# Scatters moved from the ordering and the attention layers to the relation products, and the last layers in one block

**Profiler page.** One profiled execution on the slowest core, in us unless ns is written; L12 is line 12 of the kernel. 1 busy time (PEld: TensorE's weight loads), 2 busy tenths in 40 slices (PEclk: granted clock), 3 DMA queues, 4 the chain that ended last, 5 costly groups with the idle time before them and its releaser, 6 DMA issues. The chain is left out here.

```text
span 4939.4 us, 63313 instructions
## 1 busy us (share of the span) xinstructions
PE 2643.8 (54%) x20860; PEld 2435.4 (49%) x20861; DVE 2246.4 (45%) x3184; ACT 610.4 (12%) x1251; POOL 3575.5 (72%) x3534
## 2 busy tenths in 40 slices
PE   3955236454646446464464643666663333466676
PEld 3842036354645446364463643366663333366666
DVE  6999358742786328862288722311114111131112
ACT  1817100110002100021100210200002000010001
POOL 7777777777777777777777776177773777567775
PEclk9959656785668666686565865755555555555555
DMA  1000033112421124211242212311122111211112
GB/s 38 4 2 2 2 89 114 48 54 51 126 89 52 53 50 133 85 52 53 48 142 77 78 52 45 117 51 53 53 52 41 53 53 53 42 54 52 53 53 49
DMA packets 161321, 292.19 MB, mean 59 GB/s; under 512 B 66770, under 2 KB 94940, under 8 KB 161116
## 3 DMA queue, kind: packets, MB, share of 16 engines
q0 software_dynamic: 109824, 199.76, 17.6%
q1 hardware_dynamic: 51292, 89.61, 5.3%
HBM read 263.10 MB, written 25.60 MB: 58 GB/s over the span
## 5 line engine op out<-in xcount | busy, mean ns | idle before, releaser
L1187 POOL DMA_INDIRECT held<-table,tsrc x1760 | 1758.4, 999 | 536.2 <-issue 535.3
L1244 PE MATMUL ps<-rows_of,member 128*125 128x128 f32 x2544 | 850.7, 467 | 675.1 <-DMA rows_of<-table,mark 325.9
L1244 PEld LDWEIGHTS ps<-rows_of,member 128*125 128x125 f32 x2544 | 635.8, 326 | 699.4 <-issue 699.3
L1244 PE MATMUL ps<-held,member 128*125 128x128 f32 x3520 | 611.5, 344 | 676.8 <-DVE held L1220 530.8
L1244 PEld LDWEIGHTS ps<-held,member 128*125 128x125 f32 x3520 | 560.1, 249 | 698.2 <-issue 698.2
L1547 PE MATMUL ps<-scores_src,y 125*128 125x100 bf16 x5376 | 447.0, 251 | 240.1 <-DVE y L1492 232.1
L1220 DVE TENSOR_TENSOR held<-held,ps 128x1024 f32<-128x1024 f32 (+2 forms) x228 | 269.0, 1180 | 663.2 <-DMA held<-table,tsrc 663.2
L1187 POOL DMA_INDIRECT rows_of<-table_rel,place_of x416 | 398.8, 959 | 222.9 <-issue 126.4
L1187 POOL DMA_INDIRECT rows_of<-table,tsrc x440 | 418.5, 951 | 189.1 <-issue 133.5
L1214 DVE TENSOR_TENSOR member<-group_of,ps 128x1000 f32<-128x1000 f16 (+1 forms) x108 | 124.9, 1158 | 914.4 <-PE ps L1247 462.2
L1187 POOL DMA_INDIRECT rows_of<-table,mark x416 | 393.0, 945 | 187.2 <-issue 126.5
(11 more groups left out here) (411 smaller groups left out, 3329.2 us busy)
## 6 DMA issues: line engine op xcount, KB each, us to landing
h<-place_list SPq DMA_DIRECT2D x112, 512.0 KB
held<-table,tsrc POOLq DMA_INDIRECT x1760, 2.5
table_rel<-stage SPq DMA_DIRECT2D x25, 512.0 KB, 2.6
rows_of<-table,tsrc POOLq DMA_INDIRECT x440
rows_of<-table_rel,place_of POOLq DMA_INDIRECT x416
rows_of<-table,mark POOLq DMA_INDIRECT x416
by_source<-pair,row_of POOLq DMA_INDIRECT x325
table<-h SPq DMA_DIRECT2D x24, 192.0 KB
```

Of the source, the lines that this page charges most:

```text
L1187: nc.gpsimd.indirect_dma_start(rows[n % slots][:, b * D:(b + 1) * D], None, table, bass.IndirectOffsetOnAxis(ap=index[:, i + b:i + b + 1], ...
L1244: last = nc.tensor.matmul(k.ps[0:L, bass.ds(to_acc[b], D)], one, rows[n % slots][:, b * D:(b + 1) * D], start=False, stop=False, skip_grou ...
```

**Timings so far.**

- median of 3 runs: 4936.03 us (4933.84 to 4937.59)
- profiled execution, own time: 4941.13 us
- its span: 4939.4 us
- mean granted clock of TensorE: 0.646

**Reference program.**

```python
x = layernorm(x + attention4(x, src, dst))          # four attention layers, 4 heads of 32
x = layernorm(x + relations(x, src, dst, edge_type_8))
x = layernorm(x + neighbours(x, src, dst))
x = layernorm(x + self_and_neighbours(x, src, dst))
# relations, the stage that the change rewrites most (row = src, col = dst)
W = einsum('rb,bio->rio', alpha, weight)             # 8 relations from 4 bases
h = einsum('ni,rio->rno', x, W)                      # x times 8 matrices: the relation products
agg = segment_sum(inv_deg[row] * h[edge_type, col], row)
out = layernorm(agg) * gamma + beta + bias + x @ weight_self_loop
```

**Modification.** Of the 400 scatters, 304 run in the ordering, 17 behind each of three attention layers, and 45 in the relation layer while the products are made; the list by source is then read back and taken apart there and no longer in the fourth attention sweep. In the relation layer the pads of `x` come ahead of those of the stage buffers, a product is evicted four trios behind its normalisation (two before), three PSUM areas hold products (two before), and four buffers hold turned rows. The four last programs share one block. In the first block, VectorE takes the last steps of `point` and the products for `a_wide`, and `heads_apart` and one memset move ahead of `group_points`.

```diff
-EARLY = 325
-LATER = (CE - EARLY) // 3
+EARLY = 304
+LATER = 17
 # ordering, first block
             pairs_vector(k, dve)
+            heads_by_column(k, dve)
+            last_point(k, dve)
...
-    scale(r, r, -2.0, 1.0)
-    join(z, z, r, ALU.mult)
-    for n, what in enumerate((x, y, z)):
-        ch(pool, nc.gpsimd.tensor_copy(k.point[:, :, n], what))
+    pool.sem_inc(k.pointed.sem, 1)
...
-    place(k, LP, CMID, G, 26, True, KS, k.sgroup, lambda pool: group_points(k, pool),
-          lambda pool: (heads_apart(k, pool), k.pool_step(pool, k.nc.gpsimd.memset(k.h_first[96:P, :, :], 0.0))))
+    place(k, LP, CMID, G, 26, True, KS, k.sgroup, lambda pool: (heads_apart(k, pool), group_points(k, pool)))
...
 # attention_gpsimd: LATER scatters behind each of the first three layers
     if i < 3:
         scatter(k, pool, k.late_row, k.late_pair, LATER * i, LATER * (i + 1))
-    else:
-        pool.wait_ge(k.scattered.sem, k.scattered.at(16 * CE))
...
 # prefetch_sync, fourth attention layer
-    sp.wait_ge(k.scattered.sem, k.scattered.at(16 * CE))
-    loads = [(k.sorted_pair, k.by_source.rearrange("(p c) v -> p c v", p=P)),
-             (k.w_base, p["L1_gnn_weight"].rearrange("b i o -> i b o")),
+    loads = [(k.w_base, p["L1_gnn_weight"].rearrange("b i o -> i b o")),
...
     if n == 20:
-        lists_by_source(k, dve)
+        dve.wait_ge(k.loaded.sem, k.loaded.at(16 * LOADED))
...
+LAG = 4
+def relations_gpsimd(k, pool):
+    nc.gpsimd.memset(k.eps[:, :], 1e-5).then_inc(k.pool_done.sem, 1)
+    pool.wait_ge(k.pool_done.sem, k.pool_done.at(1))
+    nc.gpsimd.memset(k.x[96:P, :, :], 0.0).then_inc(k.pool_done.sem, 1)
+    for n in range(stages):
+        pool.wait_ge(k.pool_done.sem, k.pool_done.at(2 + n))
+        nc.gpsimd.memset(k.stage[n][96:P, :], 0.0).then_inc(k.pool_done.sem, 1)
+    scatter(k, pool, k.late_row, k.late_pair, 3 * LATER, CE - EARLY)
+    pool.wait_ge(k.scattered.sem, k.scattered.at(16 * CE))
+    nc.gpsimd.dma_start(k.sorted_pair, k.by_source.rearrange("(p c) v -> p c v", p=P)).then_inc(k.sorted_in.sem, 16)
+    pool.wait_ge(k.by_source_known.sem, k.by_source_known.at(1))
+    for n in range(stages):
+        pool.wait_ge(k.tabled[n].sem, k.tabled[n].at(16 * len(range(n, G, stages))))
+    sweep_gpsimd(k, pool, k.rows, k.table_rel, k.skind, cuts(KS))
...
+# relations_vector
+    for q in range(1, TRIOS + LAG):
+        if q < TRIOS:
+            add(q)
+        if q <= TRIOS:
+            norm(q - 1)
+        if q == LAG:
+            dve.wait_ge(k.pool_done.sem, k.pool_done.at(2 + stages))
+        if q >= LAG:
+            evict(q - LAG)
+    lists_by_source(k, dve)
+    dve.sem_inc(k.by_source_known.sem, 1)
...
 def other_layers(k, out):
-    relations_layer(k)
-    neighbours_layer(k)
-    self_and_neighbours_layer(k)
-    result_of_layers(k, out)
+    with nc.Block() as block:
+        @block.gpsimd
+        def _(pool):
+            every_layer(pool, relations_gpsimd, neighbours_gpsimd, self_and_neighbours_gpsimd)
...
```

More of the change, by code:

```diff
@@ L190, in scatter, with place @@
             None).then_inc(k.scattered.sem, 16)
-def place(k, parts, cols, digits, width, padded, chunks, group_row, beside, between):
+def place(k, parts, cols, digits, width, padded, chunks, group_row, beside):
     nc = k.nc
@@ L918, in heads_apart, with heads_by_column @@
                                      base=0, pattern=[[-C, HEADS]], channel_multiplier=1))
-    ch(pool, nc.gpsimd.affine_select(out=k.own, in_=k.own, compare_op=ALU.is_ge, fill=0.0, base=C - 1,
-                                     pattern=[[C, HEADS]], channel_multiplier=-1))
-    pool.wait_ge(k.weights_in.sem, k.weights_in.at(16 * LOADS))
+    nc.gpsimd.affine_select(out=k.own, in_=k.own, compare_op=ALU.is_ge, fill=0.0, base=C - 1,
+                            pattern=[[C, HEADS]], channel_multiplier=-1).then_inc(k.pointed.sem, 1)
+    pool.wait_ge(k.pointed.sem, k.pointed.at(1))
+    ch(pool, nc.gpsimd.memset(k.h_first[96:P, :, :], 0.0))
+def heads_by_column(k, dve):
+    nc = k.nc
+    dve.wait_ge(k.pointed.sem, k.pointed.at(1))
+    dve.wait_ge(k.weights_in.sem, k.weights_in.at(16 * LOADS))
     for i in range(4):
         for n in range(2):
-            last = nc.gpsimd.tensor_scalar(k.a_wide[:, i, n, :], k.own, k.a_col[:, 2 * i + n:2 * i + n + 1], None,
+            last = nc.vector.tensor_scalar(k.a_wide[:, i, n, :], k.own, k.a_col[:, 2 * i + n:2 * i + n + 1], None,
                                            ALU.mult)
-    ch(pool, last)
+    k.dve_step(dve, last)
 def first_turned(k, q):
@@ new lines, in relation_halves @@
+def relation_halves(k, g):
+    at = 1024 * (1 + g % 3)
+    return [k.ps[0:L, at + 512 * n:at + 512 * (n + 1)] for n in range(2)]
+LAG = 4
+def relations_gpsimd(k, pool):
+    nc = k.nc
+    stages = len(k.stage)
+    nc.gpsimd.memset(k.eps[:, :], 1e-5).then_inc(k.pool_done.sem, 1)
[11 more added lines that the diff above has]
+    sweep_gpsimd(k, pool, k.rows, k.table_rel, k.skind, cuts(KS))
@@ new lines, in relations_sync, with relations_vector, attended, add @@
+def relations_sync(k, sp):
+    stages = len(k.stage)
+    table = k.table_rel.rearrange("(l g r) f -> l g (r f)", l=P, r=REL)
+    sp.wait_ge(k.pool_done.sem, k.pool_done.at(2 + stages))
+    for g in range(G):
+        sp.wait_ge(k.first_half.sem, k.first_half.at(g + 1))
+        sp.wait_ge(k.second_half.sem, k.second_half.at(g + 1))
+        sp.dma_start(table[:, g, :], k.stage[g % stages][:, :]).then_inc(k.tabled[g % stages].sem, 16)
+def relations_vector(k, dve):
+    nc, ch = k.nc, k.dve_step
+    stages = len(k.stage)
+    x, y, z, w = k.x[0:L, :, :], k.y[0:L, :, :], k.z[:, :, :], k.w[:, :, :]
+    def attended(q):
+        g = trio(q)
+        return nc.vector.tensor_tensor(
+            z[:, g, :].rearrange("p g (e c) -> p (g e) c", c=C),
+            k.ps[0:L, g.start * D:g.stop * D].rearrange("p (a c) -> p a c", c=C),
+            col(k.r100[:, g.start * HEADS:g.stop * HEADS], C), ALU.mult)
+    def add(q):
+        ch(dve, nc.vector.tensor_tensor(y[:, trio(q), :], y[:, trio(q), :], z[:, trio(q), :], ALU.add))
+        centre(k, dve, y, q)
+    def norm(q):
+        g = trio(q)
+        dve.wait_ge(k.rooted.sem, k.rooted.at(q + 1))
+        ch(dve, nc.vector.reciprocal(k.square_of[:, g], k.square_of[:, g]))
+        nc.vector.tensor_tensor(x[:, g, :], y[:, g, :], col(k.square_of[:, g], D), ALU.mult).then_inc(
+            k.normed.sem, 1)
+    def evict(q):
+        for n in range(trio_size(q)):
+            g = TRIO * q + n
+            dve.wait_ge(k.multiplied.sem, k.multiplied.at(g + q + 1))
+            if g >= stages:
+                dve.wait_ge(k.tabled[g % stages].sem, k.tabled[g % stages].at(16 * (g // stages)))
+            nc.vector.tensor_copy(k.stage[g % stages][0:L, 4 * D:], relation_halves(k, g)[1]).then_inc(
+                k.second_half.sem, 1)
+        dve.wait_ge(k.multiplied.sem, k.multiplied.at(trio(q).stop + q + 1))
+        nc.vector.tensor_copy(w[:, trio(q), :], result_in(k, 1, q).rearrange("p (g f) -> p g f", f=D)).then_inc(
+            k.taken.sem, 1)
+    total(k, lambda ins: ch(dve, ins))
+    ch(dve, attended(0))
+    add(0)
+    for q in range(1, TRIOS):
+        last = attended(q)
+    ch(dve, last)
+    dve.sem_inc(k.emptied.sem, 1)
+    dve.wait_ge(k.pool_done.sem, k.pool_done.at(2))
+    for q in range(1, TRIOS + LAG):
[9 more added lines that the diff above has]
+    dve.sem_inc(k.by_source_known.sem, 1)
+    dve.wait_ge(k.multiplied.sem, k.multiplied.at(G + TRIOS + 1))
+    for n in range(2):
+        ch(dve, nc.vector.tensor_copy(k.w_cat_t[:, n * D:(n + 1) * D], k.ps[:, 512 * n:512 * n + P]))
+    dve.sem_inc(k.taken.sem, 1)
+    ch(dve, nc.vector.tensor_tensor(k.beta[0:L, :], k.beta[0:L, :], k.bias1[0:L, :], ALU.add))
+    ch(dve, nc.vector.tensor_tensor(k.bias_l[0:L, :], k.bias_l[0:L, :], k.bias_r[0:L, :], ALU.add))
+    def beside(n):
+        if n == 10:
+            ch(dve, nc.vector.tensor_tensor(w, w, x, ALU.add))
+        if n == 14:
+            ch(dve, nc.vector.tensor_tensor(w, w, row(k.beta[0:L, :], G), ALU.add))
+    sweep_vector(k, dve, k.rows, k.sloc, cuts(KS), False, beside)
@@ new lines, in relations_scalar, with lift, evict @@
+def relations_scalar(k, act):
+    nc = k.nc
+    stages = len(k.stage)
+    y = k.y[0:L, :, :]
+    def lift(q):
+        act.wait_ge(k.turned.sem, k.turned.at(q + 1))
+        if q >= 4:
+            act.wait_ge(k.multiplied.sem, k.multiplied.at(trio(q - 4).stop + q - 3))
+        k.nc.scalar.copy(k.xt[q % 4][:, 0:L * trio_size(q)], turned_in(k, 0, q)).then_inc(k.lifted.sem, 1)
+    def evict(q):
+        for n in range(trio_size(q)):
+            g = TRIO * q + n
+            act.wait_ge(k.multiplied.sem, k.multiplied.at(g + q + 1))
+            if g >= stages:
+                act.wait_ge(k.tabled[g % stages].sem, k.tabled[g % stages].at(16 * (g // stages)))
+            nc.scalar.copy(k.stage[g % stages][0:L, 0:4 * D], relation_halves(k, g)[0]).then_inc(k.first_half.sem, 1)
```

(274 more changed lines are left out.)

463 lines of the change are left out of this document (76 added, 387 removed).

**Outcome.** Change in run time: -1.8%.

| | before | after |
|---|---|---|
| median | 4935.48 us (4 runs, 4933.84 to 4937.59) | 4849.89 us (4 runs, 4847.61 to 4851.04) |
| ratio | | 0.9823, 95% interval 0.9812 to 0.9835 |
| span of the profiled execution | 4939.4 us | 4849.3 us |
| mean granted clock of TensorE | 0.646 | 0.651 |

A forecast was written before the change was run, and what follows sets the result against it. GpSimd's gather and scatter instructions were taken to set the time almost everywhere the change acts. Gains of 31.3 + 34.5 + 16 + 8.5 + 4 = 94 us gave 4842 us, range 4824 to 4862 us.

The forecast's parts named there:

- Ordering: In the ordering stage, 21 fewer scatters at 1.49 us each save 31.3 us in full, since VectorE idles there.
- Layer boundaries: At three attention-layer boundaries, 17 scatters instead of 25 end about when the table lands: some 11.5 us each, 34.5 us.
- Relation layer: Before the relation layer's first gather, GpSimd's own 91 us chain, no longer the products, ends last: 16 us saved.
- One block: Around the last four programs, three boundaries lose their block, saving 2.8 us each, 8.5 us.
- Start of the ordering: Ahead of the first block's end, fewer GpSimd steps save an estimated 4 us.
- The rival: Relation layer: 8-byte scatters held up beside 512 KB stores, 3.8 us each, 104 us more, 4946 us; chance of slower 0.02.
- the milder one: Relation layer: VectorE's evictions slow GpSimd by some us; no chance of its own, slower overall 0.02.

**Why the forecast of 4842 us was right, and 8 us too low.**

The forecast was 4842 us, between 4824 and 4862; the changed kernel took 4849.9 us. The main cause of the gain is GpSimd's idle time in the relation layer. Before, GpSimd issued gathers and scatters without a pause almost everywhere, but waited 96.44 us there for the stores of the products (and 116.0 us ahead of the last two sweeps, which the change leaves alone). The change carries 45 of the 400 scatters, about 1.6 us each, from stretches that GpSimd paced into that wait. With the scatters put back where they were the changed kernel took 4895.9 us, and with the products made as before but the scatters moved it took 4852.8 us, against 4849.9 us for the whole change and 4935.5 us before. So of 85.6 us the scatters carry 46.0 us when taken away last and 64.3 us on top of the old products; the product pipeline carries 21.1 us alone and 2.9 us on top of the scatters. On top of the old products the 45 scatters were free: the first gather came 100.3 us behind the block's start without them and 100.8 us with them. Early pads, the new start and the single block remain: a kernel with these alone took 4917.0 us, some 18 us under the kernel before (7.1 us of it in the relation layer, 5.0 at the start, about 5 for the blocks).

The forecast said that GpSimd's instructions set the time and that the gain is a sum of five terms, 94 us. Term by term:

- **Ordering, forecast 31.3 us, 33.4 us measured.** The reason was right: VectorE's wait at the end of the ordering fell from 112 to 86 us and was not used up. The forecast priced each of 21 scatters at the 1.49 us of one undisturbed scatter; GpSimd also stalls for some 2 us at every 39th, and one such stall, at the 313th, fell away.
- **Layer boundaries, forecast 34.5 us, 28.9 us measured.** This is the step that failed most. The forecast took the table of the next layer to land about when 17 scatters end, 26.6 us behind the last gather, so that nobody would wait for it. It rested on the score loads, which wait for the same table and went out at 1260.58; that row gave only a latest moment. (Down from 39.0 us, that would have saved 12.4 us a boundary; the forecast wrote some 11.5, without a reason.) What sets the landing is VectorE's last copy into the table, in the kernel before:

```profile
1254.90 0.79 DVE L1385 COPY h<-ps 125x408 f32<-125x408 f32 x2 [0.34 <-PE ps L1431]
```

In the twelve boundaries with 17 scatters, of four kernels, the next gather starts 2.8 to 3.5 us behind the end of this copy. The copy ends 24.1 to 25.0 us behind the last gather in the kernel before, but 25.8 to 26.3 us in the changed kernel, so that the gap is 29.1 to 29.4 us and GpSimd waits 8.7 us in all for `table<-h`. In the three other kernels with 17 scatters the copy ends at 24.0 to 25.1 us and the gap is 26.8 to 28.1 us, much as forecast; in all that had 25 it was 38.6 to 39.2 us. By the means of four traces each, going from 25 to 17 scatters saves 32.6 us. The price was also checked the other way: with 24 scatters carried from the ordering to the boundaries the kernel took 4841.4 us, 8.5 us less, since 24 scatters are worth 37.5 us in the ordering and cost 29.0 us at the boundaries by the two kernels' traces.
- **Relation layer, forecast 16 us, 13.6 us measured.** The forecast was that GpSimd's own chain of pads, scatters, list and arithmetic would end last, at 91 us behind the block's start, and no longer the products; it ended last, at 93.8 us. Its scatters took 72.2 us instead of 67.1 us, most of the difference being one pause of 4.9 us where 0.30 us is usual; landing and reading back took 5.2 us where I had 7. With 36 scatters there the first gather came at 80.3 us, and with none at 81.7 us, both behind the products: the chain was the limit with 45, which is why the deeper pipeline hardly shows. An estimate from these numbers: it drops under 81.7 us at about 37 scatters (12.1 us less at 1.6 us each). The kernel with 36 there and 313 in the ordering took 4848.4 us, the same as with 45 and 304 within the spread of the runs.
- **One block, forecast 8.5 us, 5.3 us measured.** The forecast took 2.8 us a boundary from VectorE's idle time ahead of its first instruction, 4.45 us against 1.61 us. Behind the relation sweep VectorE did start 2.1 us sooner after the last matmul. Over six kernels with one block and two with four, the gaps and the tail differ by 5.3 us for three blocks.
- **Start of the ordering, estimate 4 us, 5.2 us measured.** The first scatter starts at 121.8 instead of 127.0 us, and at 127.0 again with the old start. VectorE's work on `begins` starts 2.5 us sooner, at 49.26 instead of 51.78, and the rest is a VectorE instruction in it that no longer runs beside a GpSimd memset, as these rows of before (first fence) and after show:

```profile
55.79 3.06 POOL L890 MEMSET place_rows<- 32x3400 f32 x1
56.02 3.07 DVE L292 TENSOR_SCALAR begins<-begins 128x416 f32<-128x416 f32 x1
```

```profile
53.48 0.38 DVE L291 TENSOR_SCALAR begins<-begins 128x416 f32<-128x416 f32 x1
```

The same tensor_scalar takes 3.07 us beside the memset and 0.38 us without it. The Trainium skill, SBUF — State Buffer, section "Who interferes with whom", says that a VectorE instruction in a two-port mode (`tensor_scalar` is among those that can enter one) and a GpSimd instruction shut each other out, the later one for the whole of the earlier; the trace agrees, as VectorE's instruction ends 0.24 us after GpSimd's.

These five measured terms (four from the two profiled executions, the blocks from the means) come to 33.4 + 28.9 + 13.6 + 5.3 + 5.2 = 86.4 us beside the 85.6 us of the medians. The 8 us missing from the forecast are the boundaries (5.6), the blocks (3.2) and the relation layer (2.4), less 3.3 us that two terms gave more.

The rival, that the 8-byte scatters would be held up beside the 512 KB stores (3.8 us each, 4946 us in all), did not come true. From 3030 to 3060 us the memory traffic is 215 GB/s, and scatters still start 1.49 us apart; of the 44 steps from one of the 45 scatters to the next, one took 6.1 us, one 1.9 us and all others under 1.7 us. Nor did the milder one, that VectorE's evictions would slow GpSimd: the median scatter there is busy for 1.19 us, as in the kernel before. The stretch, and two scatters in it:

```profile
3030.00:3060.00 30.00, 25.62 (x86) 13.11 (x85) 16.64 (x34) 11.54 (x37) 23.91 (x21) 1.00 0.67 215
```

```profile
3041.84 1.19 POOL L188 DMA_INDIRECT by_source<-late_pair,late_row  x1 [0.30 <-issue]
3043.33 1.19 POOL L188 DMA_INDIRECT by_source<-late_pair,late_row  x1 [0.30 <-issue]
```

(The first fence is a stretch's busy us of PE, PEld, DVE, ACT and POOL, then clock, DMA share and GB/s.) What was longer beside the stores, in the one trace that shows it, is a landing. With 36 scatters the wait behind the last one was 3.8 us, and the list took 5.3 us to come back, in this traffic:

```profile
3082.00:3086.00 4.00, 4.00 (x15) 2.11 (x14) 1.82 (x3) 1.17 (x2) 0.19 (x2) 1.00 0.97 335
```

With 45 scatters the wait was 1.7 us, when most stores were over and the DMA share was 0.08 (0.28 with the products made as before). The Trainium skill, DMA: Bandwidth & Descriptors, section "Anatomy of one DMA — SWDGE (gpsimd) path", puts a transfer from GpSimd at 2.0 us plus its bytes over 436 GB/s, by which an estimate for the 416 KB list is 3.0 us; the trace of the changed kernel has 3.43 us from issue to VectorE's first use, and 5.3 us were measured beside the stores.

Not settled: why the last table copy comes up to 26.3 us behind the last gather in the changed kernel and at 24.0 to 25.1 us in the others with 17 scatters. The medians suggest that it belongs to this kernel and not to the one execution: three other kernels with 17 scatters, whose edited stretches took 7, 10 and 3 us longer than in the changed kernel, were 2.9 and 6.8 us slower and 1.5 us faster, each some 4 us better than that. Each has one trace, so this is not shown. Open too are the 6 us by which the attention layers differ between traces of like code. The two profiled executions differ by 4.5 us more than the medians do, as the one of the kernel before lay 5.7 us above its median and the one of the changed kernel 1.2 us.

**What to carry to other kernels.**

Work of a saturated engine is only worth moving to a stretch where that engine waits, and only until its new chain there is as long as what it waited for: here, by the estimate above, some 37 of the 45 scatters were paid for by the wait, and the rest were a trade of about one for one. Two improvements to one wait overlap: the deeper pipeline was worth 21 us alone and 3 us once GpSimd's chain had moved in, so price the second by what ends last after the first. When the time at which a transfer lands decides a term, take it from its own last producer plus its latency, not from a later instruction that merely waited for it too, and give it a range: here the copies of the kernel before (24.1 to 25.0 us) and the 2.8 to 3.5 us behind them give a gap of 26.9 to 28.5 us, and 26.8 to 29.4 us were measured.

**What the runs showed of the hardware.**

GpSimd's scatters have a regular hiccup: the 40th, 79th, 118th, 157th, 196th, 235th and 274th scatter of the ordering start 3.5 to 4.4 us after the one before instead of about 1.5 us, at the same counts in all eight kernels, and so does the 313th in the four that have it. The 40th of the relation layer starts 6.1 us after its forerunner in three kernels and 3.6 us in a fourth. In two of the eight the ordering's scatters begin 5 us later, and the counts stay. So it follows the count and not the time, some 2 us each 39 scatters; what it is was not tried. And a gap that ends with a transfer wanders more than one set by GpSimd's own instructions: the boundary paced by 25 scatters varied by 0.7 us over four kernels, the one that ends with the table's landing by 2.6 us over four others. Most of that is when VectorE finishes the table (24.0 to 26.3 us behind the last gather), and less of it the 2.8 to 3.5 us from there to the next gather.
